# Gated linear attention in a four-layer network: score blocks placed by ScalarE, level work spread over four chunks

### Which function is being tuned?

```python
def step(S, inp):
    q_t, k_t, v_t, g_t = inp
    S = S * jnp.exp(g_t)[..., None] + k_t[..., None] * v_t[..., None, :]
    o_t = jnp.einsum('bhk,bhkv->bhv', q_t, S)
    return (S, o_t)
...
_, os = jax.lax.scan(step, S0, (qs, ks_, vs, gs))
...
rms = o * jax.lax.rsqrt(jnp.mean(o * o, axis=-1, keepdims=True) + EPS)
o = rms * g_norm_w * (g * jax.nn.sigmoid(g))
o = o.reshape(B, L, VALUE_DIM)
return o @ Wo
```

### Which lines change?

ScalarE takes over the copies that put the coarse blocks (from PSUM) and the summed fine blocks into `g.at`; VectorE keeps the mask and the sum. `g.fine` and `g.block` get two buffers each, and a semaphore `masked` counts the mask and the sum of each job. The plain copy of the cumulated decay before its exponential goes: ScalarE reads it directly. The levels come ahead of the operands 0 and 1 in the order of work (so `level` counts the key operand too, and `scaled` goes as a semaphore). From the third quarter on, the differences of four of the seven levels are made in the last chunk of the quarter before the preceding one, so that each of the four chunks of a quarter has some of this work. ScalarE's exponentials stand around its new copies, and VectorE's wait for the output of the chunk two before is replaced by that of `picked`.

```diff
@@ -295,7 +295,7 @@
             pe.wait_ge(s["picked"], job - 2)
         for lev in range(LEVELS + 1):
             if c == 0 and pair == 0 and lev < LEVELS:
-                pe.wait_ge(s["level"], quarter * LEVELS + lev + 1)
+                pe.wait_ge(s["level"], quarter * (LEVELS + 1) + lev + 1)
             for e in range(2):
                 h = 2 * pair + e
                 rows = slice(h * g.dk, (h + 1) * g.dk)
@@ -313,11 +313,11 @@
         b, c = divmod(n, BT)
         quarter, c4 = divmod(n, CHUNKS)
         cols = slice(c4 * P, (c4 + 1) * P)
-        if c4 == 0:
-            pe.wait_ge(s["scaled"], quarter + 1)
         if n == 0:
             for pair in range(pairs):
                 scores(n, pair)
+        if c4 == 0:
+            pe.wait_ge(s["level"], (quarter + 1) * (LEVELS + 1))
         if c < BT - 1:
 
             u = b * (BT - 1) + c
@@ -366,6 +366,10 @@
                 last = T.matmul(m.ps[:, 4 + i, t * P:(t + 1) * P], g.oT[:, k, (4 * i + t) * P:(4 * i + t + 1) * P],
                                 g.wo[:, k, :], start=k == 0, stop=k == blocks - 1)
         last.then_inc(s["y"], 1)
+
+
+LEVEL_OPS = range(2, LEVELS + 2)
+DECAYS = [*LEVEL_OPS, 0, 1]
 
 
 def gla_operand(g, quarter, j):
@@ -405,25 +409,55 @@
     act.drain()
     A(g.soft[:, :], g.soft[:, :], ACT.Ln, bias=1.0).then_inc(s["soft"], 1)
 
+    pairs = g.heads // 2
+
     def decays(quarter, which):
 
         for j in which:
-            act.wait_ge(s["diff"], quarter * (LEVELS + 2) + j + 1)
             x = gla_operand(g, quarter, j)
-            A(x, x, ACT.Exp, scale=g.decay_scale).then_inc(s["exped"], 1)
-
-    decays(0, range(LEVELS + 2))
+            if j == 0:
+                here = slice(quarter * SPAN4, (quarter + 1) * SPAN4)
+                done = A(x, g.c[:, here], ACT.Exp, scale=g.decay_scale)
+            else:
+                act.wait_ge(s["diff"], quarter * (LEVELS + 1) + (j - 1 if j > 1 else LEVELS + 1))
+                done = A(x, x, ACT.Exp, scale=g.decay_scale)
+            done.then_inc(s["exped"], 1)
+
+    def picks(n, pair):
+
+        job = n * pairs + pair
+        bank, heads = 2 * (job % 3), slice(2 * pair, 2 * pair + 2)
+        act.wait_ge(s["masked"], 2 * job + 1)
+        for lev in (FINE, FINE + 1):
+            for key, query, size, at in level_blocks(lev):
+                A(g.at[key:key + size, n % 2, heads, query:query + size], m.ps[key:key + size, bank:bank + 2, at:at + size],
+                  ACT.Copy)
+        act.wait_ge(s["masked"], 2 * job + 2)
+        for k in range(0, P, BLOCK):
+            last = A(g.at[k:k + BLOCK, n % 2, heads, k:k + BLOCK], g.block[k:k + BLOCK, job % 2, :, :], ACT.Copy)
+        last.then_inc(s["picked"], 1)
+
+    decays(0, DECAYS)
     for n in range(TILES):
         b, c = divmod(n, BT)
+        quarter, c4 = divmod(n, CHUNKS)
+        ahead = []
+        if quarter + 1 < TILES // CHUNKS and c4 < 2:
+            ahead = (DECAYS[:4], DECAYS[4:])[c4]
         if c < BT - 1:
             u = b * (BT - 1) + c
             act.wait_ge(s["kturned"], u + 1)
             A(g.ksT[:, :], m.ps[:, 7, 0:P], ACT.Copy).then_inc(s["kcopied"], 1)
+        if quarter >= 1:
+            decays(quarter + 1, ahead[:2])
+        for pair in range(pairs):
+            picks(n, pair)
+        if quarter >= 1:
+            decays(quarter + 1, ahead[2:])
         act.wait_ge(s["o_made"], n + 1)
         A(g.o[:, n, :], m.ps[:, 6, 0:g.vd], ACT.Copy).then_inc(s["o_read"], 1)
-        quarter, c4 = divmod(n, CHUNKS)
-        if quarter + 1 < TILES // CHUNKS and c4 < 2:
-            decays(quarter + 1, (range(0, 5), range(5, LEVELS + 2))[c4])
+        if quarter == 0:
+            decays(quarter + 1, ahead)
     for n in range(g.vd // P * NBLK):
         k, i = divmod(n, NBLK)
         act.wait_ge(s["o_turned"], n + 1)
@@ -453,14 +487,9 @@
     def differences(quarter, which):
 
         here = slice(quarter * SPAN4, (quarter + 1) * SPAN4)
-        if 0 in which and quarter >= 2:
-
-            dve.wait_ge(s["o_made"], CHUNKS * (quarter - 1))
         for j in which:
             to = gla_operand(g, quarter, j)
-            if j == 0:
-                last = V.tensor_copy(to, g.c[:, here])
-            elif j == 1:
+            if j == 1:
                 c3 = g.c[:, here].rearrange("p (a b) -> p a b", b=P)
                 last = V.tensor_tensor(to.rearrange("p (a b) -> p a b", b=P),
                                        c3[:, :, P - 1:P].broadcast_to([P, CHUNKS, P]), c3, ALU.subtract)
@@ -476,42 +505,37 @@
 
         here = slice(quarter * SPAN4, (quarter + 1) * SPAN4)
         for j in which:
-            dve.wait_ge(s["exped"], quarter * (LEVELS + 2) + j + 1)
+            dve.wait_ge(s["exped"], quarter * (LEVELS + 2) + DECAYS.index(j) + 1)
             x = gla_operand(g, quarter, j)
             if j == 0:
+                if quarter >= 2:
+                    dve.wait_ge(s["o_made"], CHUNKS * (quarter - 1))
                 V.tensor_tensor(g.qs[:, quarter % 2, :], x, g.qT[:, here], ALU.mult)
             elif j == 1:
-                V.tensor_tensor(x, x, g.kT[:, here], ALU.mult).then_inc(s["scaled"], 1)
+                V.tensor_tensor(x, x, g.kT[:, here], ALU.mult).then_inc(s["level"], 1)
             else:
                 l4, k4, q4 = (halves(y, j - 2) for y in (x, g.kT[:, here], g.qT[:, here]))
                 V.tensor_tensor(l4[:, :, 0, :], l4[:, :, 0, :], k4[:, :, 0, :], ALU.mult)
                 V.tensor_tensor(l4[:, :, 1, :], l4[:, :, 1, :], q4[:, :, 1, :], ALU.mult).then_inc(s["level"], 1)
 
-    differences(0, range(LEVELS + 2))
-    scaled(0, range(LEVELS + 2))
+    differences(0, [*LEVEL_OPS, 1])
+    scaled(0, DECAYS)
     for n in range(TILES):
         b, c = divmod(n, BT)
         quarter, c4 = divmod(n, CHUNKS)
-        if n >= 2:
-            dve.wait_ge(s["o_made"], n - 1)
         for pair in range(pairs):
             job = n * pairs + pair
             dve.wait_ge(s["scored"], job + 1)
             bank = 2 * (job % 3)
-            heads = slice(2 * pair, 2 * pair + 2)
             fine = (FINE + 1) * BLOCK
 
-            V.tensor_tensor(g.fine[:, :, :], m.ps[:, bank:bank + 2, 0:fine], repeat(m.masks[:, :], 2), ALU.mult)
+            V.tensor_tensor(g.fine[:, job % 2, :, :], m.ps[:, bank:bank + 2, 0:fine], repeat(m.masks[:, :], 2), ALU.mult)\
+                .then_inc(s["masked"], 1)
             dve.drain()
-            V.tensor_reduce(g.block[:, :, :], g.fine[:, :, :].rearrange("p h (l q) -> p h q l", q=BLOCK), AX, ALU.add)
-            for lev in (FINE, FINE + 1):
-                for key, query, size, at in level_blocks(lev):
-                    last = V.tensor_copy(g.at[key:key + size, n % 2, heads, query:query + size],
-                                         m.ps[key:key + size, bank:bank + 2, at:at + size])
-            dve.drain()
-            for k in range(0, P, BLOCK):
-                last = V.tensor_copy(g.at[k:k + BLOCK, n % 2, heads, k:k + BLOCK], g.block[k:k + BLOCK, :, :])
-            last.then_inc(s["picked"], 1)
+            if job >= 2:
+                dve.wait_ge(s["picked"], job - 1)
+            V.tensor_reduce(g.block[:, job % 2, :, :], g.fine[:, job % 2, :, :].rearrange("p h (l q) -> p h q l", q=BLOCK), AX,
+                            ALU.add).then_inc(s["masked"], 1)
         if c < BT - 1:
             u = b * (BT - 1) + c
             dve.wait_ge(s["update"], u + 1)
@@ -529,12 +553,13 @@
 
         if quarter + 1 < TILES // CHUNKS:
             if c4 == 0:
-                differences(quarter + 1, range(0, 5))
+                differences(quarter + 1, [*(LEVEL_OPS if quarter == 0 else LEVEL_OPS[4:]), 1])
             elif c4 == 1:
-                differences(quarter + 1, range(5, LEVELS + 2))
-                scaled(quarter + 1, range(0, 3))
+                scaled(quarter + 1, LEVEL_OPS[:4])
             elif c4 == 2:
-                scaled(quarter + 1, range(3, LEVELS + 2))
+                scaled(quarter + 1, [*LEVEL_OPS[4:], 0, 1])
+        if quarter + 2 < TILES // CHUNKS and c4 == CHUNKS - 1:
+            differences(quarter + 2, LEVEL_OPS[:4])
     dve.wait_ge(s["o_read"], TILES)
     o2 = g.o[:, :, :].rearrange("p a b -> p (a b)")
     g2 = g.gate[:, :, :].rearrange("p a b -> p (a b)")
@@ -566,7 +591,7 @@
     nc.gpsimd.tensor_tensor(g.ms[:, :], g.ms[:, :], m.nhalf[:, 0:n], ALU.pow).then_inc(s["rms"], 1)
 
 
-GLA_SEMS = ("proj", "proj_read", "soft", "diff", "exped", "scaled", "level", "scored", "picked", "kturned",
+GLA_SEMS = ("proj", "proj_read", "soft", "diff", "exped", "level", "scored", "masked", "picked", "kturned",
             "kcopied", "update", "state", "o_made", "o_read", "ms", "rms", "o_norm", "o_turned", "oT", "y")
 
 
@@ -598,8 +623,8 @@
     g.es, g.qs, g.ks = two(), two(), two()
     g.at = a.take(2 * g.heads * P).rearrange("p (a h b) -> p a h b", a=2, h=g.heads)
     g.ksT = a.take(P)
-    g.fine = a.take(2 * (FINE + 1) * BLOCK).rearrange("p (h b) -> p h b", h=2)
```

(3 more changed lines are left out.)

### What did one profiled run look like?

One profiled execution on the slowest core, in us unless ns is written; L12 is line 12 of the kernel. 1 busy time (PEld: TensorE's weight loads), 2 busy tenths in 40 slices (PEclk: granted clock), 3 DMA queues, 4 the chain that ended last, 5 costly groups with the idle time before them and its releaser, 6 DMA issues.

```text
span 3318.0 us, 85682 instructions
## 1 busy us (share of the span) xinstructions
PE 2877.0 (87%) x35131; PEld 1723.7 (52%) x35188; DVE 2383.9 (72%) x4250; ACT 1882.8 (57%) x5278; POOL 1208.9 (36%) x851
## 2 busy tenths in 40 slices
PE   4669857475979799999689999999999999999997
PEld 3444546452334423333256666666666666666664
DVE  4950279627960487777588888888888888888885
ACT  4222231126422246666468777787778777787775
POOL 0010000100000011111157766766776676676662
PEclk7569855587989989999889999999999999999999
DMA  2000000000000110000222233222332332322222
GB/s 101 2 1 0 36 2 3 1 1 0 0 0 0 34 44 25 24 22 22 92 63 66 65 76 93 62 72 64 97 77 65 97 77 66 95 61 62 60 65 51
DMA packets 48229, 153.18 MB, mean 46 GB/s; under 512 B 11552, under 2 KB 13856, under 8 KB 45952
## 3 DMA queue, kind: packets, MB, share of 16 engines
q1 hardware_dynamic: 47872, 148.11, 17.0%
HBM read 43.53 MB, written 5.44 MB: 15 GB/s over the span
## 4 chain that ended last, share of the span: by engine, by line
PE 65%; DVE 26%; ACT 2%; DVEq 2%; issue 2%; DMA 1%; POOLq 1%; ACTq 1%; SPq 0%; POOL 0%
PE ps L1481 10%; PE ps L648 7%; PE ps L1532 6%; PE ps L1499 5%; PE ps L1540 5%; DVE arena L1942 4%; DVE arena L972 4%; PE ps L1076 4%; PE ps L1104 4%; PE ps L1553 4%; PE ps L1091 3%; PE ps L1514 2%; PE ps L1559 2%; DVE arena L2022 2%; DVE pack_l L1935 2%
## 5 line engine op out<-in xcount | busy, mean ns | idle before, releaser
L1481 PE MATMUL ps<-arena 128*128 128x512 f32 x1152 | 560.2, 609 | 17.5 <-ACTq L1761 16.2
L2099 POOL TENSOR_TENSOR arena<-arena 128x1024 f32<-128x1024 f32 x190 | 448.3, 2360 | 145.5 <-DVE arena L1911 143.5
L1826 ACT ACTIVATE arena<-ps,arena 128x64 f32<-128x64 f32 x1536 | 457.0, 324 | 47.2 <-DVE arena L2022 44.1
L2105 POOL TENSOR_TENSOR arena<-arena 128x2048 f32<-128x2048 f32 x95 | 344.3, 3624 | 224.9 <-ACT arena L1768 219.8
L1241 DVE TENSOR_REDUCE arena<-ps 128x1 f32<-128x512 f32 x512 | 329.3, 685 | 77.2 <-PE ps L1076 72.1
L1203 ACT ACTIVATE arena<-ps 128x1024 f32<-128x1024 f32 x256 | 262.2, 1024 | 178.5 <-PE ps L1091 169.8
L1826 ACT ACTIVATION_READ_ACCUMULATOR arena<-ps,arena 128x1 f32 x1536 | 333.5, 217 | 0.0
L1906 DVE TENSOR_TENSOR arena<-ps,arena 128x1024 f32<-128x1024 f32 x192 | 235.0, 1224 | 110.1 <-PE ps L1481 95.6
L1481 PEld LDWEIGHTS ps<-arena 128*128 128x128 f32 x1152 | 197.0, 191 | 172.5 <-issue 158.0
L191 POOL TENSOR_SCALAR rstd<-mv 128x4 f32<-128x4 f32 x32 | 8.2, 255 | 718.4 <-DVE mv L178 718.4
L1532 PEld LDWEIGHTS ps<-arena 128*64 128x64 f32 x6144 | 189.6, 138 | 111.3 <-issue 111.3
(11 more groups left out here) (286 smaller groups left out, 5490.1 us busy)
## 6 DMA issues: line engine op xcount, KB each, us to landing
arena<-pack_l SPq DMA_DIRECT2D x144, 256.0 KB
arena<-grow SPq DMA_DIRECT2D x144, 256.0 KB
arena<-in_deep SPq DMA_DIRECT2D x6, 2649.5 KB, 10.7
arena<-pack_l SPq DMA_DIRECT2D x96, 128.0 KB
arena<-grow SPq DMA_DIRECT2D x84, 128.0 KB
arena<-in_rotary SPq DMA_DIRECT2D x6, 1024.0 KB, 7.5
pack_tern<-in_tern SPq DMA_DIRECT2D x2, 2888.0 KB, 10.7
arena<-scr_q SPq DMA_DIRECT2D x96, 48.0 KB
```

Source lines behind the costliest of these rows:

```text
L1481: last = T.matmul(m.ps[0:rows.stop - rows.start, at + half, :], f.xs[t % 2][:, rows], w.wqkv[:, j * INNER + half * BLK:j * INNER + (half + ...
L1826: last = A(f.prob[:, p, :], m.ps[:, 4 + j % 2, i * SPAN:(i + 1) * SPAN], ACT.Exp, bias=f.nmax[t % 2][:, p:p + 1], accum_out=f.rsum[t % 2][ ...
L2099: G.tensor_tensor(f.rot[t % 2][:, here], f.rot[t % 2][:, here], f.sin[:, here], ALU.add)
L2105: G.tensor_tensor(r, r, spread(f.ss[t % 2], DH), ALU.mult).then_inc(s["rotated"], 1)
```

### What were the times without the change?

| | |
|---|---|
| time, median of 3 runs | 3319.39 us (3318.19 to 3320.66) |
| profiled execution: its own time, its span | 3320.12 us, 3318.0 us |
| busy over the span: PE, DVE, ACT, POOL | 87%, 72%, 57%, 36% |
| mean granted TensorE clock | 0.911 of full speed |

### Did it help?

Change in run time: -1.1%.

The changed kernel takes 3283.69 us (four runs, 3274.5 to 3285.01) against 3319.68 us for the kernel before: a ratio of 0.9888, 95% interval 0.9876 to 0.9901.

The account below looks back on a forecast made before the run. The prediction took VectorE to bound the first twelve chunks of each layer, with TensorE the next limit in layer 1; 18 + 24 + 2 = 44 us saved gave 3275 us, range 3256 to 3296.

Parts of the forecast that it names:

- 18 in layer 0: First twelve chunks of layer 0: near VectorE's new pace, still above TensorE's, saving 12 x 1.5 = 18 us.
- 24 in layer 1: First twelve chunks of layer 1: VectorE falls to 6.7 us, TensorE stops it at about 8.0; 12 x 2.0 = 24 us.
- 2 from an earlier start: Start of each layer: levels before operands 0 and 1 start the first scores sooner, about 1 us each.
- The mechanism: Chunk loops: VectorE bounds them; taking the seven copies from it saves 1.6 us per job.
- the pace of the next limit: First twelve chunks: they come down to VectorE's 5.1 us in layer 0, TensorE's about 8.0 us in layer 1.
- The price of the copies on ScalarE: Seven copies per job at VectorE's price, 1.6 us, bring ScalarE to about 5 us per chunk in layer 1.
- slow case: ScalarE copies cost twice VectorE's; the mask-copies-output chain sets 10.5 us per chunk in layer 1, about 3325 us.
- The floor: Layer 1: TensorE's own pace, about 8.0 us per chunk, as in the last four chunks.
- VectorE's new pace: First twelve chunks of layer 0: 6.7 - 1.6 = 5.1 us per chunk, still above TensorE's pace.

### Why was the prediction right, and where its sum was off?

The forecast was 3275 us, from a sum of 44 us: 18 in layer 0, 24 in layer 1, 2 from an earlier start. Measured were 3283.7 us, 36.0 less than before. The mechanism was right; one term was too big, and another came out partly by luck.

**The main cause is that VectorE no longer makes seven small copies per job.** VectorE was full in the chunk loops, 1.6 us of its 3.0 us per job (one pair of heads in one chunk) went to these copies, and ScalarE was 17 to 25% busy. With the copies put back on VectorE, together with its wait for the output of two chunks before, and all else of the change kept, the kernel took 3314.3 us, only 6.0 under the one before. With the copies on ScalarE and the level work in three chunks as before, the exponentials behind the output copy, it took 3290.3 us, 30.0 under. The whole change gave 36.0 us, and 38.6 when it was measured again. 6.0 and 30.0 are not two parts of one sum, although they happen to add up to it, because both runs keep the earlier start of each layer and the dropped copies. The two chunk loops alone, read in the traces from the scan ahead of each to the first full-width multiplication behind it, got 5.6, 30.7 and 40.2 us shorter: moving the copies, with all else in place, is worth 34.5 us of loop (5.6 to 40.2). Spreading the level work over four chunks is worth 5.6 us or less while VectorE is full, and 9.5 us, with the exponentials' new places, once the copies are gone.

**What the forecast did not price is this spread.** It took for granted that the chunks come down to the pace of the next limit. With the level work in three chunks they did not: the first twelve chunks, those that also prepare the next quarter, then took 72.1 us in layer 0 and 102.7 in layer 1, a gain of 9.2 and 17.8 us in place of 18 and 24.

**The price of the copies on ScalarE** was taken as VectorE's, 1.6 us per job, about 5 us of work per chunk in layer 1. It is about 1.75: 0.71 us for three and 1.05 us for four, running on; ScalarE is busy 60.1 us in twelve chunks of layer 1, 5.0 each. By shape, the 32x64 copies of layer 1 (xcount | busy us, mean ns of one), first VectorE in the kernel before:

```profile
L513 DVE COPY arena<-arena 32x64 f32<-32x64 f32 x128 | 23.8, 186 | 3.9 <-issue 0.2
L509 DVE COPY arena<-ps 32x64 f32<-32x64 f32 x64 | 13.6, 212 | 0.4
```

then ScalarE after the change:

```profile
L437 ACT ACTIVATE arena<-arena 32x64 f32<-32x64 f32 x128 | 32.3, 253 | 1.9 <-DVE arena L537 0.4
L433 ACT ACTIVATE arena<-ps 32x64 f32<-32x64 f32 x64 | 13.5, 211 | 1.2 <-DVE arena L532 0.5
```

From PSUM the two engines cost about the same (the third copy of a job from PSUM, 64x128, takes 283 ns on VectorE and 271 on ScalarE), from SBUF ScalarE is a third dearer. The Trainium skill, "ScalarE: Activation LUTs", section "What ACT_TABLE_LOAD costs", gives an ACTIVATE with immediate scale and bias 186 ns plus 0.833 ns per element; for 64 elements that makes 239 ns, an estimate. The trace has 211 ns from PSUM and 253 ns from SBUF, on either side of it. The forecast's slow case, ScalarE at twice VectorE's price and the kernel at about 3325 us, did not come.

**Layer 1, 24 us forecast for the first twelve chunks:** 23.6 measured, but the closeness is partly luck. The floor was put at TensorE's own pace, 8.0 us per chunk, read from the whole stretch of the last four chunks with its end; from one chunk's output copy to the next one's (a step, below) it is 7.7 us there. The twelve chunks take 8.07 us on average, but by quarter 8.7, 7.5 and 8.0 us: the first quarter, whose level work is not spread, stayed above the floor and the second went below it. That TensorE is what stops the loop in some steps was tested: with 0.65 us of matmuls per chunk left out, steps of 7.7 us went to 7.05. In the four steps where ScalarE makes two exponentials ahead of its copies (7.1 to 8.0 us) the cut did nothing. The scores of a job go into PSUM banks from which ScalarE must first have copied the job three before, so TensorE waits there for ScalarE. The waits of the changed kernel in these twelve chunks show TensorE waiting for ScalarE's copies, and VectorE waiting for TensorE (who waited for whom: us in total, times, longest us; PEld is TensorE's loading of weights):

```profile
PEld ps L308 <- ACT arena L437: 8.4, 9, 1.7
DVE arena L549 <- PE ps L331: 7.9, 8, 2.2
```

**Layer 0, 18 us forecast for the first twelve chunks:** 13.4 measured; this is the term that was mis-sized. Each of the twelve chunks was given VectorE's new pace, 6.7 - 1.6 = 5.1 us (which by itself makes 12 x 1.6 = 19 us; the forecast put 1.5). The second and third quarter came to it (20.8 and 20.6 us for four chunks, 5.2 and 5.1 each), but the first took 26.5 us in place of 27.1 and gained almost nothing. Two things stand in the diff and were not costed. The differences of all seven levels for the second quarter fall into one chunk of the first, whose step rose from 7.03 to 9.39 us. And the last chunk of the first quarter also makes four of the differences for the third. So VectorE, rid of its copies, is still busy 23.0 us in the first quarter (24.9 before), and 18.1 and 15.7 us in the next two. With the level work in three chunks, and so without either, the first quarter took 24.3 us, so these two cost about 2 us; the rest of the miss there is not VectorE's work, which in that run filled 19.4 of the 24.3 us. Nor is VectorE's pace the whole story in the later quarters: in the third it is busy only 15.7 of 20.6 us (76%), so that its pace was met there is partly luck. Mask, ScalarE's copies, output and the next mask follow one another. The waits in layer 0's twelve chunks:

```profile
PE ps L342 <- ACT arena L437: 14.8, 10, 3.6
ACT arena L433 <- DVE arena L532: 11.0, 8, 2.4
```

TensorE waits 14.8 us for ScalarE's copies, and ScalarE 11.0 us for VectorE's mask. VectorE itself waits 6.8 us for TensorE's update of the state.

**The start of each layer, about 1 us each,** because the levels come ahead of the operands 0 and 1: 1.6 and 1.1 us measured.

**From loops to the whole:** the forecast sum was 44 us, the loops gave 40.2, the profiled execution 35.7. The last 4 us do not come with the change each time: in the profile of a second measurement the span without the two loops was 3032.1 us, against 3038.6 in the first and 3034.2 in the kernel before, and runs of the kernel before spread by 9 us themselves (13 runs from 3314.76 to 3323.73 us). In the first profiled execution 2.7 us of the 4 went near the end of the program, in code that the change does not touch, where the granted TensorE clock was lower. The changed kernel:

```profile
3216.00:3228.00 12.00, 10.60 (x171) 9.13 (x172) 4.50 (x10) 6.63 (x33) 4.86 (x3) 0.86 0.38 90
3228.00:3240.00 12.00, 9.89 (x209) 6.63 (x208) 5.67 (x11) 6.61 (x33) 3.09 (x3) 0.86 0.34 78
```

and the same work in the kernel before (the third number from the end is the granted clock):

```profile
3254.40:3266.40 12.00, 10.48 (x174) 8.22 (x175) 4.60 (x11) 7.98 (x37) 4.97 (x3) 1.00 0.38 91
3266.40:3278.40 12.00, 9.89 (x221) 6.92 (x220) 7.08 (x13) 6.24 (x35) 3.07 (x3) 1.00 0.34 79
```

One run of 64 matmuls there took 3.01 us in place of 2.08. Why the clock was lower in that stretch stays open.

### What carries over to other kernels?

Where one engine is full through a loop and another is 80% idle, moving small operations at nearly the same price pays in full only down to the next limit: here VectorE's relief of about 3.3 us per chunk in layer 1 gave 2.0 on average, because TensorE then stands at 7.7 us and the chain over ScalarE at 7.8. Evening out work over the steps of a loop is worth little while the engine is full in nearly all of them (5.6 us here at most, with all else that stayed), and more once it has slack in some steps and not in others (9.5 us, with the exponentials moved too). Cost the first pass of a pipelined schedule by itself, since its work often stands elsewhere than in the steady state: the first quarter of layer 0 gave 0.6 us where the later ones gave 5.9 and 6.9.

### What did the hardware show that was not expected?

TensorE ran at a granted clock of 0.50, which is 1.2 GHz, through twelve chunks of layer 1 in which the profile has it busy 89.9 of 96.0 us, and in the third quarter 31.4 of 32.0, mostly with small float32 matmuls. So a TensorE that the profile shows as busy did not by itself get the 2.4 GHz. The Trainium skill, "TensorE: Matmul & The Clock Gate", Part 1, says that "the default state is throttled, and activity releases the throttle"; the trace of this loop shows near-constant busy time that does not release it. Whether the shape of the matmuls is the reason was not tried.

In the last chunks of layer 0 the clock was between the two levels on average, and not the same from run to run: 0.60 in the first profile of the changed kernel and 0.81 in its repetition, where the chunk loop of that layer was 1.4 us shorter (97.51 against 98.89 us). The chip alone does not decide it: with one buffer for the summed blocks, on the chip of the repetition, it was 0.60 again. In the kernel before it was 0.50 there.

Of the double buffers, the one for the summed blocks was worth 0.6 us over both loops; the waits that came back with one buffer (14.8 us in the first twelve chunks of layer 1) took the place of 12.1 us that VectorE had waited for TensorE.
